# The first four heads of an attention kernel projected as two pairs, with the later projections moved behind the first scores

## The diff under test

The first quad is split in two pairs of heads. A pair's weights come twice, once with the even and odd rows swapped, so that each pair fill takes one table product and the two products of a unit are added once. Heads 0 and 1 are put in place by ScalarE, GpSimd and VectorE, heads 2 and 3 by DMA. Unit numbers: 0 to 5 are the pairs, 6 to 8 quad 1, 9 to 11 quad 2, 12 to 14 quad 3. The second quad is projected later: units 6 and 7 among the first scores, unit 8 in round h=1. Matmuls on a zero tile (`keep_busy`) stand in some waits. The core of the diff:

```diff
-FILL_START = 16
+FILL_START = 12
-UNIT_AT = {QUAD * g - 7 + u: (g, u) for g in range(2, QUADS) for u in range(UNITS)}
+UNIT_AT = {1: 8, 2: 9, 3: 10, 4: 11, 6: 12, 7: 13, 8: 14}
...
+            def stack_pair_keys():
+
+                sp.wait_ge(part_rests_ready, rests_done(PAIR_UNITS - 1))
+                for k in range(PAIR_HEADS):
+                    slot = PAIR_HEADS + k
+                    for a in range(2):
+                        sp.dma_start(KS[DK * a:DK * (a + 1), slot, :].bitcast(F32),
+                                     pair_k[head_rows(k), a, :]).then_inc(k_loaded[slot], 16)
...
+            def add_pair(n):
+
+                place = unit_place(n)
+                pool.wait_ge(products_ready, products_of(2 * n + 2))
+                pool.tensor_tensor(place[:, 0, :], place[:, 0, :], place[:, 1, :], ALU.add).then_inc(sums_ready, 1)
+
+            def subtract_pair(n):
+
+                pool.wait_ge(part_heads_ready, heads_done(n))
+                pool.tensor_tensor(unit_parts(n, 1), unit_place(n)[:, 0, :], unit_parts(n, 0),
+                                   ALU.subtract).then_inc(part_rests_ready, 1)
+
+            def first_key_rest(k, n, count, done):
+
+                rows, others = head_rows(k), head_rows(1 - k)
+                pool.wait_ge(first_keys_ready, count)
+                pool.tensor_tensor(KS[others, k, chunk_cols(n)], unit_place(n)[rows, 0, :],
+                                   KS[rows, k, chunk_cols(n)].bitcast(F32), ALU.subtract).then_inc(first_key_rests_ready, 1)
+                pool.wait_ge(first_key_rests_ready, done)
...
+            add_pair(0)
+            first_key_rest(0, 0, 1, 1)
+            first_query_rest(0)
+            add_pair(3)
+            pool.wait_ge(sums_ready, sums_done(3))
+            first_key_rest(1, 0, 3, 2)
+            first_query_rest(1)
+            first_key_rest(1, 2, 4, 3)
+            weight_rests(3)
+            subtract_pair(3)
+            for n in (4, 5):
+                add_pair(n)
+                subtract_pair(n)
+            weight_rests(4)
+            for n in range(PAIR_UNITS, PAIR_UNITS + UNITS):
+                rotate(n)
...
             for h in range(H):
                 exponentials(h)
-                if h + 2 < H:
-                    begin_max(h + 2)
-                if h + 2 < ACT_COPIES:
-                    copy_keys(h + 2)
                 if h == 0:
-                    round_unit(*FIRST_UNITS[-1])
-                if h - 1 in UNIT_AT:
-                    round_unit(*UNIT_AT[h - 1])
+                    round_pair(5)
+                    begin_max(2)
+                    copy_keys(2)
+                    round_unit(PAIR_UNITS)
+                elif h == 1:
+                    round_unit(PAIR_UNITS + 1)
+                    begin_max(3)
+                    copy_keys(3)
+                elif h == 2:
+                    round_unit(PAIR_UNITS + 2)
+                    begin_max(4)
...
+            for n in range(UNITS):
                 for half in range(2):
-                    products(*unit, half)
-                if unit == QUICK_UNIT:
-                    rotate_quickly()
+                    pair_products(n, half)
+            add_quickly(1)
+            add_quickly(2)
+            for half in range(2):
+                pair_products(3, half)
+            first_key_rest_quickly()
+            for half in range(2):
+                pair_products(4, half)
             dve.wait_ge(mask_loaded, 64)
             for part in range(3):
                 maximum(0, part)
-            products(*FIRST_UNITS[-1], 0)
+            for half in range(2):
+                pair_products(5, half)
...
-            for unit in FIRST_UNITS:
+            def project_unit(n):
                 for half in range(2):
-                    project(*unit, half)
+                    project(n, half)
+
+            for n in range(3):
+                project_unit(n)
+            keep_busy(8, 2)
+            project_unit(3)
+            keep_busy(6, 2)
+            project_unit(4)
+            keep_busy(6, 2)
             pe.wait_ge(mask_ready, 2)
             pe.wait_ge(keys_ones_loaded, 16)
-            pe.wait_ge(vo_ready, QUADS)
             for part in range(3):
                 first_scores(0, part)
+            project_unit(5)
             transpose_max(0)
             first_scores(1, 0)
+            project_unit(PAIR_UNITS)
             max_rows(0)
             first_scores(1, 1)
-            for h in range(H):
+
+            second_scores(0)
+            first_scores(1, 2)
+            transpose_max(1)
+            max_rows(1)
+            project_unit(PAIR_UNITS + 1)
+            first_scores(2, 0)
+            first_scores(2, 1)
+            for h in range(1, H):
                 second_scores(h)
                 if h in UNIT_AT:
-                    project(*UNIT_AT[h], 0, h)
-                if h:
-                    weigh_tokens(h - 1, (0,))
+                    project(UNIT_AT[h], 0, h)
+                weigh_tokens(h - 1, (0,))
```

More of the change, by code:

```diff
@@ L68, with kind_of, is_query, chunk_of @@
 OUT_PITCH = E + 2
+PAIR_HEADS = 2
+PAIRS = QUAD // PAIR_HEADS
+QUARTER = 4 * P
+W_PIECES = PAIRS + QUADS - 1
 UNITS = 3
[L73 to L79, removed]
-UNIT_AT = {QUAD * g - 7 + u: (g, u) for g in range(2, QUADS) for u in range(UNITS)}
-def fills_until(h):
-    return FIRST_FILLS + 2 * sum(1 for at in UNIT_AT if at <= h)
+UNIT_Q = {"pair": 1, "quad": 0}
+UNIT_KEYS = {"pair": (0, 2), "quad": (1, 2)}
+PAIR_UNITS = UNITS * PAIRS
+ALL_UNITS = PAIR_UNITS + UNITS * (QUADS - 1)
+FIRST_BANKS = [3, MAX_BANK, PROJ_BANK, 4, Y_BANK, 3] + [PROJ_BANK, Y_BANK] * 5
+UNIT_AT = {1: 8, 2: 9, 3: 10, 4: 11, 6: 12, 7: 13, 8: 14}
+def kind_of(n):
+    return "pair" if n < PAIR_UNITS else "quad"
+def is_query(n):
+    return n % UNITS == UNIT_Q[kind_of(n)]
+def chunk_of(n):
+    return UNIT_KEYS[kind_of(n)].index(n % UNITS)
+def quad_of(n):
+    return 1 + (n - PAIR_UNITS) // UNITS
+def quad_unit(quad, unit):
+    return PAIR_UNITS + UNITS * (quad - 1) + unit
+def products_of(fills):
+    return min(fills, 2 * PAIR_UNITS) + 2 * max(0, fills - 2 * PAIR_UNITS)
+def rests_done(n):
+    return n - UNITS + 1 if n < PAIR_UNITS else UNITS + 2 * (n - PAIR_UNITS) + 2
+def sums_done(n, half=0):
+    if n < PAIR_UNITS:
+        return 1 if n == 0 else n - 1
+    return PAIR_UNITS - 2 + 2 * (n - PAIR_UNITS) + half + 1
+def fills_until(h):
+    return 2 * max([PAIR_UNITS + 1] + [n for at, n in UNIT_AT.items() if at <= h]) + 2
+def keys_loaded(h):
+    slot = h % K_RING
+    own = 64 * (h // K_RING + (slot == K_RING - 1))
+    return own + (32 if slot in (2, 3) else 0)
 def cols_of(block):
@@ L187, in macaron @@
         ffn_weights_loaded = sem("ffn_weights_loaded")
-        weights_loaded = [sem(f"weights_loaded{g}") for g in range(QUADS)]
+        weights_loaded = [sem(f"weights_loaded{g}") for g in range(W_PIECES)]
         biases_loaded = sem("biases_loaded")
@@ L191, in macaron @@
         mask_loaded = sem("mask_loaded")
-        query_table_loaded = sem("query_table_loaded")
-        key_tables_loaded = [sem(f"key_tables_loaded{c}") for c in range(CHUNKS)]
+        pair_query_table_loaded = sem("pair_query_table_loaded")
+        pair_key_tables_loaded = [sem(f"pair_key_tables_loaded{c}") for c in range(CHUNKS)]
+        tables_loaded = sem("tables_loaded")
         constants_set = sem("constants_set")
@@ L277, in fill_bank, with unit_cols, unit_place, unit_parts @@
         def fill_bank(fill):
-            return FIRST_BANKS[fill % 3] if fill < FIRST_FILLS else (MAX_BANK, PROJ_BANK)[fill % 2]
+            return FIRST_BANKS[fill] if fill < len(FIRST_BANKS) else (MAX_BANK, PROJ_BANK)[fill % 2]
         def out_bank(h, t=0):
             return {H - 2: 3, H - 1: (MAX_BANK, 1, 2)[t]}.get(h, PROJ_BANK)
[L284 to L288, removed]
-                return parts_q[:, part, :]
-            return parts_k[:, quad % 2, part, (unit - 1) * CHUNK:unit * CHUNK]
+        def unit_cols(n):
+            return slice(0, NQ if is_query(n) else CHUNK)
+        def unit_place(n):
+            if n >= PAIR_UNITS:
+                return rt[:, n % 2, :, unit_cols(n)]
+            half = n // 2 % 2
+            return rt[:, n % 2, 2 * half:2 * half + 2, unit_cols(n)]
+        def unit_parts(n, part):
+            if n < PAIR_UNITS:
+                return parts_q[:, part, :] if is_query(n) else pair_k[:, part, chunk_cols(n)]
+            if is_query(n):
+                return parts_q[:, part, :]
+            return parts_k[:, key_buffer(quad_of(n)), part, chunk_cols(n)]
+        def key_buffer(quad):
+            return (quad + 1) % 2
+        def chunk_cols(n):
+            return slice(chunk_of(n) * CHUNK, (chunk_of(n) + 1) * CHUNK)
+        def w_raw(piece):
+            if piece < PAIRS:
+                return rt[:, 1, 2 + piece, :]
+            return w_quads[:, (piece - PAIRS) * QUARTER:(piece - PAIRS + 1) * QUARTER]
+        def head_rows(k):
```

(140 more changed lines are left out.)

271 lines of the change are left out of this document (162 added, 109 removed).

## The computation

```
x = x + 0.5 * ffn(layernorm(x))          # token shift, sigmoid gate, squared relu
x = x + attention(layernorm(x))          # below
x = x + 0.5 * ffn(layernorm(x))

# attention: x is (2, 1024, 128), H = 16 heads, DK = 64
q = (x @ wq.T + bq) per head;  k, v likewise
q, k = rope(q, k)        # q * cos + rotate(q) * sin, rotate swaps even and odd columns
scores = where(causal, -inf, q @ k.T)
out = softmax(scores / 8) @ v;  return out @ wo.T + bo
```

## Where the time went without the edit

| what | us |
|---|---|
| median of the runs | 173.2 |
| profiled execution, its time | 172.63 |
| profiled execution, span of the slowest core | 170.8 |
| TensorE busy in the span | 148.1 (87%) |
| VectorE, ScalarE, GpSimd busy | 116.3, 65.3, 77.5 |
| TensorE busy in 36 to 66 us, by stretches (36:44, 44:50, 50:58, 58:66) | 3.14, 3.65, 5.24, 7.20 |
| its granted clock there, as a share of full speed | 0.85, 0.63, 0.62, 0.50 |
| TensorE busy in 80 to 100 us | 19.21 of 20, clock 1.00 |
| GpSimd, one rest of 128x512 (mean) | 1.31 |
| one stacking DMA of keys, issue to landing (median) | 3.0 |

### One profiled run, no edit

The page is one execution under the profiler, slowest core; times in us unless marked ns, Lnnn a source line. Parts: engine busy times, 40 slices in busy tenths (PEclk is TensorE's granted clock), DMA queues, the critical chain, the costliest instruction groups (busy, mean ns, idle before and its releaser), DMA issues.

```text
span 170.8 us, 3025 instructions; the slowest of 8 cores (167.0 to 170.8 us)
## 1 busy us (share of the span) xinstructions
PE 148.1 (87%) x1001; PEld 127.2 (74%) x1002; DVE 116.3 (68%) x349; ACT 65.3 (38%) x144; POOL 77.5 (45%) x94
## 2 busy tenths in 40 slices
PE   7489998673383989999899999999999999998990
PEld 2147796542262979899799999999999999998570
DVE  1761697599948854776977889977667776634532
ACT  3035353514155371525337135257243433335020
POOL 4651746299196190309699706599724000000200
PEclk9978997598585555999999999999999999999999
DMA  3999930005999519993282595581884000000001
GB/s 67 259 303 323 298 70 0 0 10 119 224 244 213 150 46 223 237 219 68 69 189 61 126 202 124 116 186 27 178 191 102 2 4 0 0 0 4 0 0 34
DMA packets 12853, 20.02 MB, mean 117 GB/s; under 512 B 2347, under 2 KB 8598, under 8 KB 12837
## 3 DMA queue, kind: packets, MB, share of 16 engines
q1 hardware_dynamic: 12837, 19.82, 48.0%
HBM read 8.93 MB, written 2.43 MB: 67 GB/s over the span
## 4 chain that ended last, share of the span: by engine, by line
PE 65%; DVE 15%; POOL 7%; DMA 5%; issue 4%; ACT 2%; SPq 1%; DVEq 0%; POOLq 0%
PE PS L1060 21%; PE PS L1023 8%; PE PS L1077 6%; PE PS L998 6%; DVE rt L738 5%; PE PS L984 5%; PE PS L1039 3%; DVE early L767 3%; PE PS L893 3%; DMA X<-in_x 2%; DMA KS<-parts_k 2%; DVE rt L749 2%; POOL parts_q L460 2%; PE PS L901 2%; PE PS L899 2%
## 5 line engine op out<-in xcount | busy, mean ns | idle before, releaser
L1060 PE MATMUL PS<-early,XN 128*128 128x264 f32 (+7 forms) x256 | 46.9, 319 | 0.0
L767 DVE TENSOR_TENSOR early<-PS,early 128x231 f32<-128x231 f32 (+6 forms) x112 | 32.8, 293 | 11.1 <-PE PS L1009 5.8
L1060 PEld LDWEIGHTS PS<-early,XN 128*128 128x128 f32 x256 | 38.5, 195 | 2.0
L456 POOL TENSOR_TENSOR rt<-rt 128x512 f32<-128x512 f32 (+1 forms) x22 | 23.4, 1082 | 17.7 <-DVE rt L738 17.7
L998 PE MATMUL PS<-QS,KS 128*128 128x264 f32 (+7 forms) x128 | 27.7, 321 | 0.8 <-DMA KS<-parts_k 0.8
L592 ACT ACTIVATE early<-PS 128x496 f32<-128x496 f32 (+1 forms) x48 | 21.0, 502 | 16.4 <-PE PS L1023 16.4
L738 DVE SCALAR_TENSOR_TENSOR rt<-PS,b_all,rope_k 128x512 f32<-128x512 f32 x32 | 22.2, 743 | 1.9 <-PE PS L984 1.6
L998 PEld LDWEIGHTS PS<-QS,KS 128*128 128x128 f32 x128 | 21.3, 208 | 1.4 <-issue 1.2
L984 PE MATMUL PS<-xs,ws 128*128 128x512 f32 x48 | 16.1, 467 | 5.2 <-DVE rt L738 5.1
L460 POOL TENSOR_TENSOR parts_k<-rt,parts_k 128x512 f32<-128x512 f32 x14 | 18.0, 1310 | 4.3 <-ACT parts_k L569 4.3
L578 ACT ACTIVATE early<-PS 128x264 f32<-128x264 f32 x16 | 6.2, 390 | 35.7 <-PE PS L1009 35.7
(11 more groups left out here) (108 smaller groups left out, 205.4 us busy)
## 6 DMA issues: line engine op xcount, KB each, us to landing
KS<-parts_k SPq DMA_DIRECT2D x64, 128.0 KB, 3.0
q_scratch<-parts_q SPq DMA_DIRECT2D x16, 132.0 KB, 2.5
QS<-q_scratch SPq DMA_DIRECT2D x8, 264.0 KB, 4.2
rope_k<-in_rope_k SPq DMA_DIRECT2D x2, 1024.0 KB, 13.7
QB<-q_scratch SPq DMA_DIRECT2D x4, 264.0 KB, 5.0
rt<-in_w SPq DMA_DIRECT2D x4, 256.0 KB, 6.7
rope_q<-in_rope_q SPq DMA_DIRECT2D x1, 528.0 KB, 7.9
X<-in_x SPq DMA_DIRECT2D x2, 256.0 KB, 4.3
```

The source lines that it names most:

```text
L456: pool.tensor_tensor(place[:, 2 * half, :], place[:, 2 * half, :], place[:, 3 - 2 * half, :], ALU.add).then_inc(sums_ready, 1)
L767: dve.tensor_tensor(place, PS[:, bank_of(h, part), start:start + cols_of(b)], place, ALU.max).then_inc(max_steps, 1)
L1060: done = pe.matmul(PS[:, Y_BANK, b * PITCH:NQ], XN[:, b, :], PT[:, h % 2, col:col + cols_of(b)], start=(b == 0), stop=(b == PARTS[2][-1][0]))
```

## Expected

The chain making head 0's keys bounds the start, a full TensorE from about 66 us. 3 us gained less 5, 1 and 1.9 is about 5 us slower, against up to 4 from zero matmuls: 174.0 us, range 167.5 to 179.0.

## Measured

Run time went up by 5.2%.

| | before | after |
|---|---|---|
| median of 4 runs, us | 173.75 | 183.18 |
| ratio, 95% interval | | 1.052 (1.045 to 1.059) |
| span of the slowest core, us | 170.8 (core 0) | 180.2 (core 3) |
| TensorE busy, us | 148.1 | 160.3 |
| TensorE waiting for stacked keys (same cores), us | 0.8 | 7.7 |

The kernel became 5.2% slower. The time is that of the slowest of eight cores, and cores of one kernel differ in when their clock falls.

What follows compares the result with a forecast made beforehand.

Steps and rivals of the forecast that it cites:

- the early gain and its loss: Before the full stage: first scores near 40, some 10 us earlier; heads 2 and 3 still by DMA, leaving 3 us by round 2.
- head 4's wait: Round 2: unit 8 is rounded after head 2's exponentials, keys ready 9.5 us after its second scores, wait about 5 us.
- the clock: After the wait for head 4's keys: half clock, costing perhaps 1 us.
- the zero matmuls: They may keep the clock up where it was 0.50 to 0.62, worth up to 4 us.
- The unit more in the loop: In the stage where TensorE is full: one unit more of work adds 1.9 us.

## Looking back

### Why the prediction was wrong

**The main cause of the slower time.** The keys of heads 4, 8 and 12 reach TensorE late, because the last key unit of each quad is now projected one round ahead of its use (second quad, before: ahead of the loop) or two (third and fourth, before: three), and TensorE's clock falls to half after such a wait: on all eight cores after the wait for head 4, on four after that for head 8. Head 4's keys are held up by the queries of their quad as well. With only the dependences on these key units cut (the heads behind them then use the first 512 keys twice) and all work kept, the kernel took 175.0 us, against 183.2 for the changed kernel and 174.4 for the kernel before in the same session. With the queries of the second quad rounded earlier as well, it took 167.7, 170.4 and 173.3 us, and 185.4 in an execution in which two cores ran at a clock of 0.80. So neither the longer loop nor the added matmuls (1045 in place of 1001) make the kernel slower than before, since both stay in these runs.

**Right: the early gain and its loss.** First scores were forecast near 40, and came at 40.98; head 2's keys at 56.5, and came at 57.1; the second scores of heads 1 and 2 at 58.5 and 68.5, and came at 58.67 and 68.05 on the slowest core. For the last figure this is in part luck: on the other seven cores the second scores of head 2 started at 63.3 to 65.5, as the round of head 1 (from the start of its second scores to the next head's) took 7.7 to 8.4 us there and 9.4 on the slowest. The saving of 9 us shrinks to 3.7 because the keys of heads 2 and 3 still pass GpSimd's queue and a stacking DMA.

**Right in kind: head 4's wait.** Forecast 5 us, measured 3.85 on the slowest core and 2.4 to 3.9 on all. The keys were forecast 9.5 us after head 2's second scores and came after 7.8; TensorE asked for them after 4.0, forecast 4.35. Only half of its cause was named. Besides the last key unit, whose rounding stands behind head 2's exponentials, the queries of the same quad hold SyncE's queue, and stackings issued directly behind their loads took some 4 us to land beyond the issue, in place of some 1.8: with the key unit's dependence cut for heads 4 to 7 alone the kernel took 181.4 us, with only the queries rounded earlier 184.0. Either alone leaves the wait.

**The step that failed: the clock.** The half clock after the wait was put at about 1 us, and the zero matmuls were credited with up to 4 us, which moved the forecast from a sum about 5 us slower (some 178 us) down to 174.0. What was measured, on the slowest core: the two rounds with the wait for head 4 and behind it (those of heads 2 and 3) take 23.1 us, and 13.4 on a core without late keys when the dependences were cut and the queries rounded earlier. Of these 9.7 us, 3.85 are the wait, so the half clock cost 5.9 us, six times the forecast; TensorE was busy throughout from 76 to 88 us at a clock of 0.50. Against the kernel before the two rounds take 8.1 us more and not 9.7, since there the first of them projected a unit of keys, where it now projects queries, and the second held among others a wait of 0.63 us for VectorE. With zero matmuls put into the wait for head 4 the clock stayed full on five of eight cores and the round behind it took 7.0 us, not 9.2 to 10.6, so that this cost is one of its own; the kernel took 182.8 us all the same, for three cores still lost the clock.

The added zero matmuls stand where TensorE waits before 41 us, and there the clock is full (1.00 in 36 to 44 us). But nothing stands in the gaps from 50 to 57 us or in the wait for head 4, and on the slowest core the clock was 0.53 in 50 to 58 us and 0.50 in 76 to 88. Without any of them the executions took 183.5 to 188.6 us, median 186.5, so that they are worth between nothing and 3.3 us, none of it in the wait that set the time. The Trainium skill, in "TensorE: Matmul & The Clock Gate", section "Part 1: The HAM clock gate", calls the throttled state the default that activity releases; the trace of the slowest core agrees: the same four matmuls of the weighing take 1.85 us after the wait, at a clock of 0.50, and a round later, TensorE having been busy in between, 1.00 us at 1.00.

**A missed term: heads 8 and 12.** Their last key units also come one round later than before. The forecast had no wait there; they cost 1.26 and 1.62 us on the slowest core, and with what followed it the second wait made its round, that of head 10, 1.9 us longer. Cutting these two dependences as well took the kernel from 181.4 to 175.0 us, more than the waits' length, since on some cores a round at half clock follows the wait for head 8.

**The unit more in the loop** was put at 1.9 us; rounds 4 to 9 lost 3.07 us, and without the 1.26 of head 8's wait 1.8 (a round with a key unit takes 7.0 us, one without a unit 5.45). The sum on the slowest core of each kernel: 3.7 gained by the second scores of head 1, 0.2 lost in round 1, 8.1 in rounds 2 and 3, 3.1 in rounds 4 to 9, 1.9 in round 10, together 9.5 us later at the last head, where the spans differ by 9.4.

**Still open**: why the clock falls on one core and not on another after the same wait, what makes a stacking behind the query loads slow, and what the added zero matmuls are worth.

### What to carry to other kernels

When work is moved behind the start of a loop, count for every consumer in it how many rounds lie between producer and first use, through each engine's program order, and compare with before: a gain at the front is soon lost to a shorter lead in the steady part. Look for all chains that end in the same data; if two have nearly the same length, shortening one shows little. Price a wait of a full TensorE as its length plus the slower matmuls behind it, and remember that the slowest of eight cores is the one that pays.

### What was not expected of the hardware

The same wait is followed by half clock on one core and not on another. In the changed kernel, TensorE waited 1.22 us for head 8's keys on core 0 and 1.24 on core 1. Stretches of core 0 and then of core 1, where the wait begins in the first row:

```profile
100.00:103.00 3.00, 1.94 (x16) 1.68 (x14) 2.12 (x7) 0.00 (x0) 0.85 (x1) 1.00 0.66 153
103.00:106.00 3.00, 2.82 (x22) 2.64 (x23) 1.81 (x5) 0.78 (x2) 2.44 (x3) 0.85 0.95 213
106.00:109.00 3.00, 3.00 (x14) 2.90 (x14) 1.50 (x6) 1.48 (x3) 0.00 (x0) 0.50 0.90 199
```

```profile
104.00:107.00 3.00, 1.89 (x16) 1.63 (x14) 2.07 (x7) 0.00 (x0) 0.79 (x1) 1.00 0.67 154
107.00:110.00 3.00, 2.85 (x26) 2.67 (x27) 1.85 (x5) 0.78 (x2) 2.44 (x3) 1.00 0.89 206
110.00:113.00 3.00, 3.00 (x23) 2.75 (x22) 2.63 (x8) 1.29 (x3) 0.00 (x0) 1.00 0.93 214
```

TensorE's busy times agree within 0.05 us in each row, and the clock falls to 0.50 on core 0 alone; its rounds 6 and 7 took 8.5 and 9.6 us, those of core 1 7.9 and 7.0. Four of the eight cores went each way. The Trainium skill, in the same section of "TensorE: Matmul & The Clock Gate", says that the chip's look at activity runs freely and does not restart with the kernel; the two cores fit that, though no run here tests it.

A stacking DMA takes longer to land than to issue: in the changed kernel's chain that ended last, 2.33 us pass from the start of the last issue for head 4's keys to their landing, and the issues take mostly 0.5 to 0.6 us each on SyncE's queue. The Trainium skill, for a DMA issued through GpSimd ("DMA: Bandwidth & Descriptors", section "Anatomy of one DMA — SWDGE (gpsimd) path"), puts most of the fixed cost into the receipt of the write; the stackings here are issued by SyncE, and no run here splits their time.
